# A macaron layer: two experts take their last bias on TensorE, the last expert goes by single tiles, and the attention's entry is reordered

**Profiler page.** The page is one execution under the profiler, slowest core; times in us unless marked ns, Lnnn a source line. Parts: engine busy times, 40 slices in busy tenths (PEclk is TensorE's granted clock), DMA queues, the critical chain, the costliest instruction groups (busy, mean ns, idle before and its releaser), DMA issues.

```text
span 407.2 us, 8256 instructions
## 1 busy us (share of the span) xinstructions
PE 396.5 (97%) x2811; PEld 304.3 (75%) x2811; DVE 302.3 (74%) x1026; ACT 295.0 (72%) x823; POOL 265.4 (65%) x352
## 2 busy tenths in 40 slices
PE   7999989999999999999999999999999999999995
PEld 6888866777777877667777777777777776779885
DVE  6869498989988479998784887888659998454322
ACT  3555699887788577888883889887768889824463
POOL 5365168998999848989874889888835865511000
PEclk9999999999999999999999999999999999999999
DMA  6992000000000000000000000000051000001511
GB/s 201 267 273 64 2 1 2 2 1 2 0 2 2 0 2 2 0 2 2 1 2 0 2 2 1 2 2 0 3 159 49 2 0 2 2 0 54 163 49 47
DMA packets 23155, 13.93 MB, mean 34 GB/s; under 512 B 7053, under 2 KB 20938, under 8 KB 23114
## 3 DMA queue, kind: packets, MB, share of 16 engines
q1 hardware_dynamic: 22960, 13.34, 12.4%
q10 hardware_dynamic: 154, 0.07, 0.1%
HBM read 12.35 MB, written 1.05 MB: 33 GB/s over the span
## 4 chain that ended last, share of the span: by engine, by line
PE 82%; DVE 10%; POOL 4%; ACT 3%; issue 1%; POOLq 0%; DVEq 0%; ACTq 0%
PE bank L1247 15%; PE bank L1231 14%; PE bank L1218 14%; PE bank L1113 6%; PE bank L1102 6%; PE bank L1015 6%; PE bank L1016 4%; PE bank L1017 4%; PE bank L1265 4%; DVE prob L900 2%; ACT prob L618 2%; POOL prob L449 2%; PE bank L1256 2%; PE bank L1128 1%; PE bank L1088 1%; PE bank L1035 1%
## 5 line engine op out<-in xcount | busy, mean ns | idle before, releaser
L449 POOL TENSOR_TENSOR prob<-prob,row_rec 128x384 f32<-128x384 f32 (+3 forms) x256 | 176.4, 722 | 58.1 <-DVE row_rec L907 58.0
L618 ACT ACTIVATE prob<-prob,neg_max 128x128 f32<-128x128 f32 (+3 forms) x256 | 140.2, 549 | 30.0 <-DVE neg_max L900 30.0
L900 DVE CUSTOM_DVE_ANT_0 prob<-bank,mask 128x128 f32<-128x128 f32 (+3 forms) x256 | 109.4, 483 | 25.0 <-PE bank L1218 24.2
L1231 PE MATMUL bank<-ident,prob 128*128 128x128 f32 x640 | 85.8, 273 | 1.4 <-ACT probT L628 0.9
L1231 PEld LDWEIGHTS bank<-ident,prob 128*128 128x128 f32 x640 | 74.8, 141 | 14.6 <-ACT probT L628 1.5
L1247 PE MATMUL bank<-probT,v_sb 128*64 128x256 f32 (+3 forms) x512 | 76.0, 439 | 0.0
L916 DVE COPY probT<-bank 128x512 f32<-128x512 f32 (+1 forms) x96 | 56.2, 595 | 23.1 <-PE bank L1231 20.9
L1247 PEld LDWEIGHTS bank<-probT,v_sb 128*64 128x64 f32 x512 | 33.9, 136 | 42.8 <-issue 38.2
L628 ACT COPY probT<-bank 128x512 f32<-128x512 f32 (+1 forms) x96 | 48.4, 511 | 13.5 <-PE bank L1231 11.4
L618 ACT ACTIVATION_READ_ACCUMULATOR prob<-prob,neg_max 128x1 f32 x256 | 47.9, 187 | 0.0
L1218 PE MATMUL bank<-k_hi,q_lo 64*128 64x128 f32 (+3 forms) x256 | 44.9, 345 | 1.3 <-DVE q_lo L830 1.3
(11 more groups left out here) (110 smaller groups left out, 635.3 us busy)
## 6 DMA issues: line engine op xcount, KB each, us to landing
w_sb<-in_L_ffn_w SPq DMA_DIRECT2D x32, 256.0 KB, 5.1
out_x<-x_res SPq DMA_DIRECT2D x8, 128.0 KB, 1.8
x_res<-in_L_attn_resid_stream SPq DMA_DIRECT2D x2, 256.0 KB, 4.5
probT<-in_L_attn_W_q SPq DMA_DIRECT2D x1, 512.0 KB, 7.0
probT<-in_L_attn_W_k SPq DMA_DIRECT2D x1, 512.0 KB, 9.8
probT<-in_L_attn_W_v SPq DMA_DIRECT2D x1, 512.0 KB, 8.7
wo<-in_L_attn_W_o SPq DMA_DIRECT2D x1, 512.0 KB, 8.0
bv_row<-in_L_attn_b_v SPq DMA_DIRECT2D x1, 512.0 KB, 7.2
```

What stands on the lines that cost most here:

```text
L449: pool.tensor_tensor(chunk, chunk, row_rec[:, p % 2, s:s + 1].broadcast_to([P, P * (qi + 1)]), ALU.mult).then_inc(prob_ready, 1)
L618: act.activation(chunk, chunk, ACT.Exp, bias=neg_max[:, p % 2, s:s + 1], scale=-1.0, accum_out=row_sum[:, p % 2, s:s + 1]).then_inc(exp_do ...
L900: dve.tensor_tensor_reduce(prob[:, p % 2, h, Q_AT[qi]:Q_AT[qi] + w], src, mask[:, S - w:S], -SCALE, BIG, ALU.add, ALU.min, neg_max[:, p % ...
L1231: ins = pe.transpose(bank[:, at + (qi - key) * P:at + (qi - key + 1) * P], prob[:, p % 2, h, Q_AT[qi] + key * P:Q_AT[qi] + (key + 1) * P], ...
```

**Starting point.**

| what | value |
|---|---|
| median of 3 | 409.12 us (408.6 to 409.71) |
| profiled execution: own time, span | 409.04 us, 407.2 us |
| granted TensorE clock | 1.0 |
| busy: PE, DVE, ACT, POOL | 396.5, 302.3, 295.0, 265.4 us |
| chain that ended last, by engine | PE 82%, DVE 10%, POOL 4%, ACT 3%, issue 1% |
| the chain from 53.31 to 63.67 us | ScalarE alone (exps, q and k high parts, one copy) |
| the chain from 63.72 to 91.95 us | TensorE alone |

**Task.**

```
x = x + 0.5 * ffn(norm(x))
x = x + attention(norm(x))          # causal, normed again with a scale and a shift inside
x = x + 0.5 * ffn(norm(x))

ffn(x):
    g   = norm2(x) @ attn_w + attn_b + x          # norm2 with scale and shift
    h   = gelu(g[expert e] @ w1[e] + b1[e])       # every expert has its fixed rows: 2 tiles of 128
    y   = h @ w2[e] + b2[e]
    out = gelu(y @ next_w + next_b)
attention(x):
    q, k, v = x @ W + b;  p = softmax(causal(q k^T / 8));  out = (p v) @ W_o + b_o
```

**Modification.** Experts 6 and 7 of each FFN no longer get next_b from VectorE: TensorE adds it as a product of a row of ones with next_b into the same PSUM tile, and ScalarE's Gelu reads PSUM. Expert 7 runs its y, next product, Gelu and (in the second FFN) residual and store tile by tile. At the entry, the q projection of the second head pair goes after expert 7's products, into MISC; VectorE makes its high part before the first mask, its low part after the eighth; the two first V evictions move into the second step, and the V projection into MISC waits for that low part. The written load of the exp table is gone. In the second step two copies of transposes stand between the last exps; in the last three steps `evac_z` moves by one place. Waits on counters are renumbered to match (not shown).

```diff
+        ones = sb("ones", [1, P])
...
+        LAST_O_BANK = [banks[7], banks[3]]
...
+            for e in range(E - 1):
                 sp.wait_ge(resid_done, resids(1, e))
                 sp.dma_start(expert_tiles(out_dram, e), expert_tiles(x_res, e)).then_inc(out_done, 16)
-            sp.wait_ge(out_done, 16 * E)
+            for m in range(MB):
+                sp.wait_ge(resid_done, resids(1, E - 1, m))
+                sp.dma_start(tile_of(out_dram, E - 1, m), tile_of(x_res, E - 1, m)).then_inc(out_done, 16)
+            sp.wait_ge(out_done, 16 * (E + 1))
...
+                def output_tile(m):
+
+                    k, i = 1, TB - 1
+                    act.wait_ge(y_full, outputs(f, E - 1, m))
+                    act.activation(yT[:, k + 2 * m, i * P:(i + 1) * P], Y_BANK[1 - m][:, 0:P],
+                                   ACT.Identity, bias=consts[:, C_B2 + E - 1:C_B2 + E]).then_inc(y_ready, 1)
...
+                def finish_biased(e):
+
+                    act.wait_ge(next_full, outputs(f, e))
+                    act.wait_ge(resid_done, resids(f, e - 2))
+                    act.activation(o_sb[e % 2], o_view(e), ACT.Gelu).then_inc(o_ready, 1)
+
+                def finish_tile(m):
+
+                    act.wait_ge(next_full, outputs(f, E - 1, m))
+                    act.wait_ge(resid_done, resids(f, E - 3))
+                    act.activation(o_sb[(E - 1) % 2][:, m, :], LAST_O_BANK[m][:, 0:P], ACT.Gelu).then_inc(o_ready, 1)
...
                             finish(E - 3)
                         if f == 0 and e == E - 1:
                             qk_high(3, k_hi, 1, C_BK + 1, banks[4])
-                            finish(E - 2)
+                            finish_biased(E - 2)
                         if k == 0 and e == TB - 1:
                             norm_affine(f, 1)
-                        if f + e > 0:
+                        if e == E - 1:
+                            for m in range(MB):
+                                output_tile(m)
+                        elif f + e > 0:
                             output(e)
 
                 experts(0)
                 finish(TB - 2)
                 finish(TB - 1)
                 experts(1)
-                if f == 0:
-                    qk_high(4, q_hi, 1, C_BQ + 1, banks[3])
-                else:
-                    finish(E - 2)
-                finish(E - 1)
-                if f == 0:
-                    load_table(ACT.Exp)
+                if f == 1:
+                    finish_biased(E - 2)
+                for m in range(MB):
+                    finish_tile(m)
...
                 for s in range(CPP):
                     exp_chunk(g, p, s)
+                    if g == 1 and s == CPP - 3:
+                        evac_pt(*before(b, p, 1), 1)
+                    if g == 1 and s == CPP - 2:
+                        evac_pt(*before(b, p, 1), 3)
                     if g == 1 and s == 3:
                         qk_high(g * 2 + 3, k_hi, par, C_BK + nxt, K_BANK)
                         qk_high(g * 2 + 4, q_hi, par, C_BQ + nxt, Q_BANK)
-                if g >= 2:
+                if 2 <= g < G - 3:
                     evac_z(*before(b, p, 2))
                 if g - 1 in X_STEPS:
                     act.wait_ge(xin_ready, X_STEPS[g - 1] + 1)
                 if 1 < g < G - 1:
                     qk_high(g * 2 + 3, k_hi, par, C_BK + nxt, K_BANK)
                     qk_high(g * 2 + 4, q_hi, par, C_BQ + nxt, Q_BANK)
-                if g >= 1:
+                if g >= 2:
                     evac_pt(*before(b, p, 1), 1)
+                if g >= G - 3:
+                    evac_z(*before(b, p, 2))
+                if g >= 2:
                     evac_pt(*before(b, p, 1), 3)
...
+            def residual_tile(m):
+
+                dve.wait_ge(o_ready, outputs(1, E - 1, m))
+                tile_out = tile_of(x_res, E - 1, m)
+                dve.scalar_tensor_tensor(tile_out, o_sb[(E - 1) % 2][:, m, :], 0.5, tile_out, ALU.mult, ALU.add
+                                         ).then_inc(resid_done, 1)
...
             residual(0, 5)
-            next_bias(0, 6)
             qk_low(3, k_lo, k_hi, 1, C_BK + 1, banks[4])
-            next_bias(0, 7)
-            qk_low(4, q_lo, q_hi, 1, C_BQ + 1, banks[3])
+            dve.wait_ge(kq_full, 4)
+            dve.tensor_scalar(q_hi[:, 1, :], MISC[:], consts[:, C_BQ + 1:C_BQ + 2], None, ALU.add).then_inc(qk_hi_ready, 1)
...
                 reciprocals(g, p % 2, 0)
                 mask_max(b, p, CPP - 1)
                 if g == 0:
-                    evac_v(0)
-                    evac_side_v(0)
+                    qk_low(4, q_lo, q_hi, 1, C_BQ + 1, MISC)
                 if g >= 2 and has_v(g - 1):
                     evac_v(g - 1)
                 if g == 1:
                     evac_pt(*before(b, p, 1), 0)
                     qk_low(g * 2 + 3, k_lo, k_hi, par, C_BK + nxt, K_BANK)
                     qk_low(g * 2 + 4, q_lo, q_hi, par, C_BQ + nxt, Q_BANK)
+                    evac_side_v(0)
+                    evac_v(0)
...
-            for e in range(TB, E - 1):
+            for e in range(TB, E - 2):
                 next_bias(1, e)
                 residual(1, e)
-            next_bias(1, E - 1)
-            residual(1, E - 1)
+            residual(1, E - 2)
+            for m in range(MB):
+                residual_tile(m)
...
+            def output_tile(f, m):
+
+                e = E - 1
+                par, cols = e % 2, slice(m * P, (m + 1) * P)
+                pe.wait_ge(y_ready, outputs(f, e - 2 + m))
+                for c in range(FC):
+                    pe.wait_ge(h_ready, (f * E + e) * FC + c + 1)
+                    ins = pe.matmul(Y_BANK[1 - m][:, 0:P], w2_sb[:, e % NW, c, :], hT[:, par, c, cols],
+                                    start=(c == 0), stop=(c == FC - 1))
+                ins.then_inc(y_full, 1)
...
+            def next_tile(f, e, m):
+
+                k, i = e // TB, e % TB
+                out_tile = LAST_O_BANK[m][:, 0:P] if e == E - 1 else O_BANK[i][:, m * P:(m + 1) * P]
+                if e == E - 1 and m == 1:
+                    pe.wait_ge(o_biased, biases(f, E - 3))
+                pe.matmul(out_tile, ones[:], nb_row[0:1, 0, :], start=True, stop=False)
+                pe.wait_ge(y_ready, outputs(f, e, m if e == E - 1 else 0))
+                return pe.matmul(out_tile, yT[:, k + 2 * m, i * P:(i + 1) * P], wnext[:], start=False, stop=True)
+
+            def next_biased(f):
+
+                for m in range(MB):
+                    ins = next_tile(f, E - 2, m)
                 ins.then_inc(next_full, 1)
...
                         pe.wait_ge(o_biased, E - 3)
                         project_qk(0, 1, 1, banks[4])
                         pe.wait_ge(h_ready, (E - 1) * FC + 2)
-                        next_dense(f, e - 1)
+                        next_biased(f)
                     if k == 0 and e == TB - 1:
                         second_front(f)
-                    if f + e > 0:
+                    if e == E - 1:
+                        for m in range(MB):
+                            output_tile(f, m)
+                    elif f + e > 0:
                         output(f, e)
...
                 next_dense(f, TB - 2)
                 next_dense(f, TB - 1)
                 experts(f, 1)
+                if f == 1:
+                    next_biased(f)
+                for m in range(MB):
+                    next_tile(f, E - 1, m).then_inc(next_full, 1)
                 if f == 0:
-                    pe.wait_ge(o_biased, E - 2)
-                    project_qk(0, 1, 0, banks[3])
-                else:
-                    next_dense(f, E - 2)
-                next_dense(f, E - 1)
+                    pe.wait_ge(o_ready, outputs(0, E - 2))
+                    project_qk(0, 1, 0, MISC)
...
                 scores(p, 0)
                 scores(p, 2)
                 if g == 0:
-                    pe.wait_ge(kq_ready, 4)
+                    pe.wait_ge(kq_ready, 3)
+                    pe.wait_ge(o_ready, outputs(0, E - 1, 1))
...
-                    if g >= 1:
+                    if g == 0:
+                        pe.wait_ge(o_ready, outputs(0, E - 1, 1))
+                        project_v(0, SIDE_V[0], ZT).then_inc(v_side_full, 1)
+                        pe.wait_ge(kq_ready, 4)
+                    else:
                         pe.wait_ge(misc_free, g)
                     project_v(b + (p >= 5), v_place(g), MISC).then_inc(misc_full, 1)
-                if g == 0:
-                    pe.wait_ge(o_biased, E)
-                    project_v(0, SIDE_V[0], ZT).then_inc(v_side_full, 1)
                 if g >= 1:
                     transposes(*before(b, p, 1), 2)
                     transposes(*before(b, p, 1), 3)
```

More of the change, by code:

```diff
@@ L205, in macaron_kernel @@
         pool_init = sem("pool_init")
+        ones_ready = sem("ones_ready")
         ident_ready = sem("ident_ready")
@@ L308, in expert_tiles, with resids, biases, outputs @@
```

(55 more changed lines are left out.)

**Predicted.** Waits were taken to run through ScalarE's exps to 63.2 us, then almost wholly through TensorE. 409.1 + 3.0 (entry) - 0.5 (end) = 411.6 us, put at 411.4 us for slack; range 409.3 to 413.4 us.

**Effect.** The kernel now needs 2.2% more time.

The changed kernel takes 418.12 us (median of 4 runs, 416.84 to 419.19) against 409.06 us before (median of 4, 408.6 to 409.71): 9.06 us slower, ratio 1.0219 with a 95% interval of 1.0203 to 1.0235. The profiled execution took 416.84 us, the shortest of the four, so its trace accounts for 7.8 us of the 9.06.

What follows compares the result with a forecast made beforehand.

Steps and rivals of the forecast that it cites:

- The wait for the V bank: Second step's V projection on TensorE: waits for VectorE's late V eviction, from transposes done near 62.1 to about 64.9 us.
- What the wait brings behind it: Four transpose groups and ScalarE's copy follow the V projection; third step's scores start near 67 instead of 64.1 us.
- Two bias products (0.2 us each): On TensorE before the first scores: two added products of 0.2 us each for every expert it took over.
- The first two masks: Attention entry: first step's mask near 52.6 us; second step's first mask from 56.85 to about 57.9 us.
- The table load: Entry, ScalarE, 1.28 us: before the first mask, exps start 0.5 us earlier than before; behind it, 0.8 us later.
- the favourable branch: Entry: exp table load runs before the first mask, so exps start 0.5 us earlier than in the kernel before.
- the low part near 56.4 us: Second step: VectorE makes q's low part after the eighth mask; V projection (0.8 us), then the scores, wait for it.
- The end: Last bias add leaves the chain, final residual handles half a tile pair; ends near 404.5 instead of 405.0 us, 0.5 won.
- Slack in later steps: Later steps absorb a little, 411.6 to 411.4 us; if VectorE and GpSimd steps absorb all 3 us, 408.6 us.

**Why the prediction was wrong.**

The prediction was 411.4 us with a range of 409.3 to 413.4 us; the direction was right, the size was not: 2.3 us of loss were forecast and 9.06 us came. The main cause of the measured outcome is the one it named, the eviction of V behind the second step's low parts, on which TensorE waits (4.84 us of the 9.06); but it priced that without the clock, and put too little before it and at the end.

The cause is shown from both sides. With the two V evictions alone put back into the first step, the changed kernel took 413.28 us, 4.84 us less. With that late eviction alone put into the kernel before, it took 412.99 us, 3.93 us more. Going on from the 413.28 us, the whole old entry order (q of the second head pair projected and split ahead of the last products) gave 411.8 us, another 1.48 us; and the bias product from 128 rows instead of one gave 409.2 us, another 2.60 us, level with the kernel before. So of 9.06 us about 4.8 belong to the late eviction, 1.5 to the late q with what was reordered around it, and 2.6 to the one-row bias products. The shares depend on the order: the bias product from 128 rows, as the only change, gave back 3.30 us. The late q was not run alone; its 1.5 us is the difference of two medians of four runs, one of which has a run at 416.21 us. The other parts of the change were still in the kernel that took 409.2 us, so together they cost nothing.

**The wait for the V bank: right in cause and length.** It was forecast that TensorE stands from about 62.1 to 64.9 us because VectorE evicts V only after a copy and two low parts. The trace shows a wait of 2.86 us that ends with the eviction, at 67.12 us, 2.2 us later than forecast, because all before it came later.

**What the wait brings behind it: missed.** The V projection and the transposes behind it were put at about 2.1 us, their length at full clock. After a stretch of 3 us in which TensorE worked 0.27 us, its granted clock fell to 0.5, that is 1.2 GHz, until about 71 us, and twelve transposes took 2.76 us instead of 1.47. From the V projection to the third step's scores it took 3.78 us; with the two V evictions put back early it was 2.19 us, at full clock. So the forecast was about 1.7 us short here. ScalarE's copy before its last exp, the exp and the reciprocals all waited for the transposes. The page "TensorE: Matmul & The Clock Gate" of the Trainium skill, section "What's actually happening", says that the throttled clock is the default and that activity releases it; the trace agrees as far as it goes, with 1.00, then 0.50 behind a stretch of little work, then 1.00 again at 71 us while TensorE works. Which pause is hit varies: with the bias product from 128 rows the half clock came behind the pause of 2.21 us for q's low part, and none behind the 2.86 us.

**"Two bias products (0.2 us each)": the step that failed first.** A product from one row took 0.41 us, and the product of 128 rows behind it 0.42 us instead of 0.22 us: 0.83 us per tile, 3.3 us for the four tiles of experts 6 and 7 in each FFN, where the next products of the two experts took 0.9 us before. The forecast had 0.8 us more per FFN; it was 2.4 us. With 128 rows both took 0.22 us. The page "TensorEngine Tiling (Array Packing)" of the Trainium skill, section "Key Properties", says that changing the tiling mode drains TensorE. The doubled starts of both products fit that; a drain itself no row shows.

**The first two masks: mis-sized.** The first step's first mask was put at 52.6 us and came at 53.81 us. It followed the start of the first scores by 1.14 us, as before, so what delayed it were the one-row products: from the first bias product to the first scores it was 5.81 us, against 3.61 us from the first next product before. The q projection that the forecast added there stood ahead of the first scores before, too (49.26 us). The second step's first mask was forecast at 57.9 us and came at 59.86 us, 3.0 us later than before instead of 1.0. From mask to mask it took 0.75 us longer than forecast, because a term was left out: the low part near 56.4 us, its 0.7 us and the 0.8 us of the V projection already give 57.9 us, but that is when the scores can start, and the mask came 0.99 us behind their start (58.87 us). The low part made up some of this: it came 0.4 us sooner after the first mask than forecast.

**The table load: the favourable branch came, and the gain did not.** It ran at 52.38 us, right behind the last Gelu and ahead of the first mask. But exps started at 54.15 us, 0.9 us later than before, since the mask was late. With the old entry order and the 128-row products the exps did start 0.4 us earlier than before, at 52.80 us, close to the 0.5 us forecast.

**The end: wrong sign.** It was to win 0.5 us by single tiles and by a bias add less, and it lost 0.95 us: eight products one after the other took 3.3 us. With the 128-row products the same end was 0.58 us shorter than before, so the plan was right and the price of the one-row product was the error. Against the forecast the end is 1.45 us short.

**Slack in later steps: none.** The forecast took off 0.2 us for it. The first product with V was 6.85 us late, and expert 7 of the second FFN 7.10 us.

These misses add up in the trace: 1.2 us by the first mask, 0.75 us more by the second, 1.7 us behind the V wait, 0.25 us in smaller steps between, and 1.45 us at the end, 5.35 us in all. With the forecast's sum of 411.6 us that makes 416.95 us, against 416.84 us of the profiled execution. The profile of the changed kernel accounts for 7.8 us; the rest of the 9.06 us lies in its longer executions. In the kernel with the early evictions one of four runs took 416.21 us at a mean clock of 0.990, the other three 413.18 to 413.31 us at 0.996 to 0.997, so stretches at half clock probably differ between executions; where they lie in the longer ones is not known.

**What to carry to other kernels.**

When an eviction is moved back in the list of one engine, look for the next product that writes the same bank, and ask what stands between: here two low parts and a copy on VectorE came between the V projection and the next one, and TensorE, which the whole kernel waits for, stood still. A pause of TensorE can cost more than its length: behind the one of 2.86 us about 1.6 us more were lost at half clock, while in the kernel with 128-row bias products the same pause was followed by full clock; so give such a pause a range. When a bias is added on TensorE, keep the rows of neighbouring products alike: one row between products of 128 rows cost 2.6 to 3.3 us here. Even without that, and with the old entry order, the change only came out level with the kernel before (409.2 against 409.13 us).

**What the runs showed of the hardware.**

A product from 1 row and a product from 128 rows, taken in turn, start 0.41 to 0.42 us apart at full clock, against 0.22 us where both have 128 rows, with the same 128 columns. The weight loads themselves were equally long (0.18 and 0.19 us). A smaller surcharge stands where the scores, from 64 rows, follow a projection from 128 rows: 0.33 us from start to start (52.34 to 52.67 us in the changed kernel), against 0.23 us between two products of that projection.

A pause of TensorE of 2.86 us was followed by a granted clock of 0.5 in the changed kernel and in the kernel before with the late eviction alone. With the bias product from 128 rows the same pause was followed by full clock, and the half clock came behind the pause of 2.21 us (0.50 from 60 to 62 us). With the evictions early that pause of 2.21 us stood alone, and the clock was 1.00 from 60 to 72 us.
